# Attention scores computed per head and 64 tokens in quarters of the TensorE array

### What is the reference?

```python
B, S, _ = state.shape                     # 32, 512, 512; context is 32, 77, 512
xs = layernorm(state, ln_gamma, ln_beta)
xc = layernorm(context, ln_gamma, ln_beta)
q = split_heads(xs @ Wq + bq)             # 16 heads of 64
k = split_heads(xc @ Wk + bk)
v = split_heads(xc @ Wv + bv)
scores = jnp.einsum('bhqd,bhkd->bhqk', q, k) * scale
attn = jax.nn.softmax(scores, axis=-1)
o = jnp.einsum('bhqk,bhkd->bhqd', attn, v)
out = o.transpose(0, 2, 1, 3).reshape(B, S, 1024) @ Wo + bo + state
```

### Which lines change?

The keys are copied into `k_s` without zero blocks, both heads by one copy: head 0 in partitions 0 to 63, head 1 in 64 to 127, 77 columns each. A 128-token tile of a pair is computed by four matmuls: per head (64 rows of the array) and per 64 tokens (64 columns of the array), each with a 64x64 stationary and 77 moving columns. A score bank now holds one head for all 512 tokens, and the views of maxima, sums and probabilities follow that. The waits of the scores (queries, keys, all exponentials of the pair before) move ahead of the last chunk of the query projection that precedes the scores. One unit of the output projection moves from the step with p = 7 to that with p = 6. At the end of the last batch these waits stand between output units.

```diff
-    for a in range(2):
-        rows, cols = slice(a * DH, (a + 1) * DH), slice(a * KEYS, (a + 1) * KEYS)
...
-        nc.vector.tensor_copy(k_s[rows, pairs, cols], k_in[rows, pairs]).then_inc(keys_ready, 1)
+    nc.vector.tensor_copy(k_s[:, pairs, :], k_in[:, pairs]).then_inc(keys_ready, 1)
...
-OUT_UNITS = {3: UNITS[0:5], 4: UNITS[5:10], 5: UNITS[10:15], 6: UNITS[15:16], 7: UNITS[16:25], 0: UNITS[25:32]}
+OUT_UNITS = {3: UNITS[0:5], 4: UNITS[5:10], 5: UNITS[10:15], 6: UNITS[15:17], 7: UNITS[17:25], 0: UNITS[25:32]}
...
 for c in range(DC):
+    if score and c == DC - 1:
+        scores_may_begin(*score)
     mm = three_passes(nc, ps_proj[Q_BANK[p]][:, :], (wq_s[:, 0, c, cols], wq_s[:, 1, c, cols]),
                       (x_s[:, 0, c, :], x_s[:, 1, c, :]), c == 0, c == DC - 1)
...
-def scores(b, p, first):
+def scores_may_begin(b, p, first):
     j = PAIRS * b + p
     pe.wait_ge(q_ready, j + 1)
...
+    if not (first and p == 0):
+        pe.wait_ge(exp_ready, 2 * j)
+
+def scores(b, p):
     for t in range(QT):
-        h = t // 2
-        if t % 2 == 0 and not (first and p == 0):
-            pe.wait_ge(exp_ready, 2 * j + h - 1)
-        mm = nc.tensor.matmul(ps_s[h][:, (t % 2) * W2:(t % 2 + 1) * W2], query_tile(p, t),
-                              k_s[:, p, :], start=True, stop=True)
-        if t % 2 == 1:
-            mm.then_inc(scores_ready, 1)
+        for a in range(2):
+            head = slice(a * DH, (a + 1) * DH)
+            for c in range(2):
+                toks = slice(c * DH, (c + 1) * DH)
+                mm = nc.tensor.matmul(ps_s[a][toks, t * KEYS:(t + 1) * KEYS], query_tile(p, t)[head, toks],
+                                      k_s[head, p, :], start=True, stop=True)
+            if t == QT - 1:
+                mm.then_inc(scores_ready, 1)
```

More of the change, by code:

```diff
@@ L168, in x_low, with project_first_queries @@
                           ALU.subtract).then_inc(done, 1)
-def project_first_queries(nc, pe, g, bank, b):
+def project_first_queries(nc, pe, g, bank, b, before_last=None):
     DC, wq_s, x_s = g["DC"], g["wq_s"], g["x_s"]
@@ L175, in project_first_queries @@
         pe.wait_ge(g["x_split_g"] if c < DC // 2 else g["x_split_v"], DC // 2 * b + c % 2 + 1)
+        if before_last and c == DC - 1:
+            before_last()
         mm = three_passes(nc, bank[:, :], (wq_s[:, 0, c, 0:P], wq_s[:, 1, c, 0:P]),
@@ L584, in attend @@
         q_s = sb(st, "q_s", [P, 2, S])
-        k_s = sb(st, "k_s", [P, PAIRS, W2])
+        k_s = sb(st, "k_s", [P, PAIRS, KEYS])
         v_r = sb(st, "v_r", [P, KB, PAIRS, 2, DH])
@@ L591, in attend @@
         bo_b = sb(st, "bo_b", [P, D])
-        neg_max = sb(st, "neg_max", [P, 2, QT, 2])
-        sums = sb(st, "sums", [P, 2, QT, 2])
-        recip = sb(st, "recip", [P, 2, QT, 2])
+        neg_max = sb(st, "neg_max", [P, 2, 2, QT])
+        sums = sb(st, "sums", [P, 2, 2, QT])
+        recip = sb(st, "recip", [P, 2, 2, QT])
         ps_proj = [banks[0], banks[1]]
@@ L601, in attend @@
         v_loaded = sem("v_loaded")
-        keys_zeroed = sem("keys_zeroed")
         values_zeroed = sem("values_zeroed")
@@ L663, in batch @@
                 if not last:
-                    sp.wait_ge(keys_ready, 4 * b + 4)
+                    sp.wait_ge(keys_ready, 2 * b + 2)
                     load_keys(sp, g, next_key)
@@ L692, in divide @@
                 for h in range(2):
-                    pr = prob[:, p % 2, 2 * h:2 * h + 2].rearrange("p t a k -> p (t a) k")[:, :, 0:KEYS]
-                    rc = recip[:, p % 2, 2 * h:2 * h + 2].rearrange("p t a -> p (t a)")
+                    pr = prob[:, p % 2, :, h, 0:KEYS]
+                    rc = recip[:, p % 2, h]
                     pool.wait_ge(recip_ready, 2 * (PAIRS * b + p) + h + 1)
-                    pool.tensor_tensor(pr, pr, rc[:, :, None].to_broadcast([P, 4, KEYS]), ALU.mult).then_inc(probs_ready, 1)
-            pool.memset(k_s[:, :, :], 0.0).then_inc(keys_zeroed, 1)
+                    pool.tensor_tensor(pr, pr, rc[:, :, None].to_broadcast([P, QT, KEYS]), ALU.mult).then_inc(probs_ready, 1)
             pool.memset(v_r[:, KB - 1], 0.0).then_inc(values_zeroed, 1)
@@ L733, in copy_keys @@
                 pairs = slice(0, KEYS_EARLY) if part == 0 else slice(KEYS_EARLY, PAIRS)
-                for a in range(2):
-                    rows, cols = slice(a * DH, (a + 1) * DH), slice(a * KEYS, (a + 1) * KEYS)
-                    dve.wait_ge(k_loaded, 16 * (b + 1))
-                    if used is not None:
-                        dve.wait_ge(scores_ready, used)
-                    nc.vector.tensor_copy(k_s[rows, pairs, cols], k_in[rows, pairs]).then_inc(keys_ready, 1)
+                dve.wait_ge(k_loaded, 16 * (b + 1))
+                if used is not None:
+                    dve.wait_ge(scores_ready, used)
+                nc.vector.tensor_copy(k_s[:, pairs, :], k_in[:, pairs]).then_inc(keys_ready, 1)
             def maxima(b, p):
@@ L743, in maxima @@
                     dve.wait_ge(scores_ready, 2 * (PAIRS * b + p) + h + 1)
-                    nc.vector.tensor_reduce(neg_max[:, p % 2, 2 * h:2 * h + 2, :].rearrange("p t a -> p (t a)"),
-                                            ps_s[h][:, 0:2 * W2].rearrange("p (t k) -> p t k", k=KEYS),
+                    nc.vector.tensor_reduce(neg_max[:, p % 2, h], ps_s[h][:, 0:QT * KEYS].rearrange("p (t k) -> p t k", k=KEYS),
                                             AX_X, ALU.max, negate=True).then_inc(max_ready, 1)
@@ L758, in reciprocals @@
                     dve.wait_ge(exp_ready, 2 * (PAIRS * b + p) + h + 1)
-                    nc.vector.reciprocal(recip[:, p % 2, 2 * h:2 * h + 2, :], sums[:, p % 2, 2 * h:2 * h + 2, :]).then_inc(recip_ready, 1)
+                    nc.vector.reciprocal(recip[:, p % 2, h], sums[:, p % 2, h]).then_inc(recip_ready, 1)
             def output_low(b, half):
@@ L776, in add_residual @@
                 nc.vector.tensor_tensor(o_out[:, t % 2, :], ps_o[t][:, :], x_bo[:, t, :], ALU.add).then_inc(out_ready, 1)
-            dve.wait_ge(keys_zeroed, 1)
             copy_keys(0, 0, None)
@@ L854, in exponentials @@
                     act.wait_ge(max_ready, 2 * j + h + 1)
[L855 to L859, removed]
+                    for t in range(QT):
+                        last = nc.scalar.activation(prob[:, p % 2, t, h, 0:KEYS], ps_s[h][:, t * KEYS:(t + 1) * KEYS], ACT.Exp,
+                                                    bias=neg_max[:, p % 2, h, t:t + 1],
+                                                    accum_out=sums[:, p % 2, h, t:t + 1])
                     last.then_inc(exp_ready, 1)
@@ L902, in transpose_x, with project_queries @@
                 last.then_inc(x_transposed, 1)
-            def project_queries(b, p, first):
+            def project_queries(b, p, first, score):
                 if p == 0:
                     pe.wait_ge(xT_ready, DC * (b + 1))
-                    return project_first_queries(nc, pe, g, ps_proj[0], b)
+                    return project_first_queries(nc, pe, g, ps_proj[0], b, lambda: scores_may_begin(*score))
                 if p == 1 and not first:
@@ L924, in scores @@
                 if p == 0:
-                    pe.wait_ge(keys_ready, 4 * b + 2)
+                    pe.wait_ge(keys_ready, 2 * b + 1)
                 if p == KEYS_EARLY:
-                    pe.wait_ge(keys_ready, 4 * b + 4)
+                    pe.wait_ge(keys_ready, 2 * b + 2)
+                if not (first and p == 0):
+                    pe.wait_ge(exp_ready, 2 * j)
+            def scores(b, p):
                 for t in range(QT):
-                    h = t // 2
-                    if t % 2 == 0 and not (first and p == 0):
-                        pe.wait_ge(exp_ready, 2 * j + h - 1)
-                    mm = nc.tensor.matmul(ps_s[h][:, (t % 2) * W2:(t % 2 + 1) * W2], query_tile(p, t),
-                                          k_s[:, p, :], start=True, stop=True)
-                    if t % 2 == 1:
-                        mm.then_inc(scores_ready, 1)
+                    for a in range(2):
[6 more added lines that the diff above has]
+                            mm.then_inc(scores_ready, 1)
             def weigh_values(b, half, first):
@@ L971, in batch @@
                     one = None if past == 0 and p < 1 else (b - (p < 1), (p - 1) % PAIRS)
+                    score = one and (*one, past == 0)
                     if p < 7 and not (past == 0 and p == 0):
-                        project_queries(b, p, past == 0)
+                        project_queries(b, p, past == 0, score)
                     if one:
-                        scores(*one, past == 0)
+                        scores(*one)
                     if 3 <= p < 3 + DC and not last:
@@ L984, in batch @@
                     if p == 6:
-                        project_queries(b, 7, past == 0)
+                        project_queries(b, 7, past == 0, (b, 6, past == 0))
             batch(0, 0, False)
@@ L991, in _ @@
             batch(B - 1, 2, True)
```

(7 more changed lines are left out.)

### What does the profiler show before the change?

One profiled execution on the slowest core, in us unless ns is written; L12 is line 12 of the kernel. 1 busy time (PEld: TensorE's weight loads), 2 busy tenths in 40 slices (PEclk: granted clock), 3 DMA queues, 4 the chain that ended last, 5 costly groups with the idle time before them and its releaser, 6 DMA issues.

```text
span 2257.3 us, 58975 instructions
## 1 busy us (share of the span) xinstructions
PE 2212.5 (98%) x22032; PEld 1858.0 (82%) x22032; DVE 1251.7 (55%) x2696; ACT 1028.9 (46%) x4735; POOL 694.3 (31%) x793
## 2 busy tenths in 40 slices
PE   6999889999999999999999999999999999999998
PEld 5888678888888888888888888888888888888886
DVE  7333365555565555656555556556565555555642
ACT  3222154444554544545444545445454444454541
POOL 2000133333332333333333333233333333333321
PEclk9999999999999999999999999999999999999999
DMA  7342322322222322232232222333323222222221
GB/s 247 109 132 106 106 65 67 83 67 71 83 61 79 84 84 84 79 84 76 69 84 62 76 75 69 79 84 84 84 79 84 72 73 81 63 79 69 75 56 53
DMA packets 114308, 187.07 MB, mean 83 GB/s; under 512 B 42208, under 2 KB 42208, under 8 KB 114272
## 3 DMA queue, kind: packets, MB, share of 16 engines
q1 hardware_dynamic: 105632, 165.59, 26.5%
q10 hardware_dynamic: 8640, 20.98, 2.4%
HBM read 132.00 MB, written 54.53 MB: 83 GB/s over the span
## 4 chain that ended last, share of the span: by engine, by line
PE 86%; DVE 1%; ACT 0%; POOL 0%; DMA 0%; issue 0%; DVEq 0%; POOLq 0%; SPq 0%
PE bank L38 22%; PE bank L39 21%; PE bank L40 21%; PE bank L932 12%; PE bank L952 8%; PE bank L900 2%; ACT prob L857 0%; DMA x_in<-in_x 0%; DVE o_s L766 0%; DVE x_stats L128 0%; POOL x_s L167 0%; POOL prob L696 0%; POOL x_rstd L146 0%; ACT o_s L867 0%; DVE x_n L153 0%
## 5 line engine op out<-in xcount | busy, mean ns | idle before, releaser
L696 POOL TENSOR_TENSOR prob<-prob,recip 128x308 f32<-128x308 f32 x512 | 389.4, 776 | 1209.2 <-DVE recip L759 1209.2
L857 ACT ACTIVATE prob<-bank,neg_max 128x77 f32<-128x77 f32 x2048 | 633.7, 336 | 168.2 <-DVE neg_max L744 168.2
L844 ACT ACTIVATE q_s<-bank,bq_c 128x512 f32<-128x512 f32 x256 | 176.0, 688 | 821.0 <-PE bank L40 791.7
L744 DVE TENSOR_REDUCE neg_max<-bank 128x4 f32<-128x308 f32 x512 | 241.8, 478 | 525.6 <-PE bank L932 515.7
L857 ACT ACTIVATION_READ_ACCUMULATOR prob<-bank,neg_max 128x1 f32 x2048 | 441.1, 215 | 0.0
L38 PE MATMUL bank<-wo_s,o_s 128*128 128x512 f32 x1024 | 422.7, 413 | 1.5 <-DVE o_s L766 1.5
L38 PE MATMUL bank<-x_s,wq_s 128*128 128x512 f32 x1024 | 415.2, 406 | 7.7 <-POOL x_s L167 7.4
L39 PE MATMUL bank<-x_s,wq_s 128*128 128x512 f32 x1024 | 408.3, 399 | 0.0
L40 PE MATMUL bank<-x_s,wq_s 128*128 128x512 f32 x1024 | 407.5, 398 | 0.0
L39 PE MATMUL bank<-wo_s,o_s 128*128 128x512 f32 x1024 | 405.5, 396 | 0.0
L40 PE MATMUL bank<-wo_s,o_s 128*128 128x512 f32 x1024 | 405.3, 396 | 0.0
(11 more groups left out here) (79 smaller groups left out, 2069.8 us busy)
## 6 DMA issues: line engine op xcount, KB each, us to landing
x_in<-in_x SPq DMA_DIRECT2D x32, 1024.0 KB, 5.6
v_r<-v_scratch SPq DMA_DIRECT2D x128, 256.0 KB
x_bo<-in_x SPq DMA_DIRECT2D x32, 1024.0 KB, 5.8
out<-o_out SPq DMA_DIRECT2D x128, 256.0 KB, 2.1
v_scratch<-v_st ACTq DMA_DIRECT2D x20, 512.0 KB, 3.6
k_scratch<-k_st ACTq DMA_DIRECT2D x40, 256.0 KB, 2.0
k_in<-k_scratch SPq DMA_DIRECT2D x32, 308.0 KB, 3.2
v_r<-v_scratch SPq DMA_DIRECT2D x128, 52.0 KB
```

The source lines that it names most:

```text
L696: pool.tensor_tensor(pr, pr, rc[:, :, None].to_broadcast([P, 4, KEYS]), ALU.mult).then_inc(probs_ready, 1)
L744: nc.vector.tensor_reduce(neg_max[:, p % 2, 2 * h:2 * h + 2, :].rearrange("p t a -> p (t a)"), ps_s[h][:, 0:2 * W2].rearrange("p (t k) -> ...
L844: nc.scalar.activation(q_s[:, p % 2, :].rearrange("d (t q i) -> d q t i", t=QT, q=QUADS), ps_proj[Q_BANK[p]][:, :].rearrange("d (q t i) -> ...
L857: last = nc.scalar.activation(prob[:, p % 2, t, a, 0:KEYS], ps_s[h][:, n * KEYS:(n + 1) * KEYS], ACT.Exp, bias=neg_max[:, p % 2, t, a:a + ...
```

### How fast was the old version?

| what | us |
|---|---|
| median of 3 runs (lowest to highest) | 2258.55 (2256.15 to 2260.57) |
| profiled execution, its own time | 2259.39 |
| its span | 2257.3 |
| PE busy | 2212.5 (98%) |
| PEld busy | 1858.0 (82%) |
| DVE busy | 1251.7 (55%) |
| ACT busy | 1028.9 (46%) |
| POOL busy | 694.3 (31%) |
| chain that ended last: share of PE | 86% |
| of it, scores matmul (L932) | 12% |
| of it, value matmul (L952) | 8% |

### Did it help?

Run time went up by 1.8%.

The kernel with the change took 2295.54 us (median of 4, 2294.49 to 2313.72) against 2258.64 us before: ratio 1.0183, 95% interval 1.0132 to 1.0234. It is slower by 37 us, where a gain of 90 us was forecast. Three of the four executions lie within 2 us of each other; the fourth, 2313.72 us, ran at a granted clock of 0.975 and widens the interval. The profiled execution took 2296.19 us, its span 2294.4 us; the mean granted clock of TensorE went from 0.994 to 0.983.

A forecast was written before the change was run, and what follows sets the result against it. The prediction took TensorE, busy for 98% of the span, as the bound. A saving of 0.35 us per pair over 256 pairs, 90 us, off 2258.64 us gave 2168 us, between 2125 and 2212.

The forecast's parts named there:

- scores in quarters are cheaper: Scores matmul on TensorE: a pair falls from 1.05 us by 0.24 to 0.53, taken as 0.35, 90 us in all.
- streaming: Scores of a pair: if the array's quarters run at once, 8 x 77 columns at 0.85 ns take 0.52 us.
- the loss per instruction: Scores of a pair: about 12 ns lost on each small-tile instruction, as in the value matmul, making 0.62 us per pair.
- the slower way out of the tiles: First full-width matmul after tiles: 0.43 us against the usual 0.24, so 0.19 more, making 0.81 us per pair.
- this cost counts nearly in full: TensorE, 98% busy: what a pair's scores cost it counts nearly in full in the kernel's time, 256 times.
- the earlier waits cost little: Score waits ahead of the projection's last chunk: exponentials end early enough, some 2.5 us remain, so little cost.
- The way to the other side: Scores: quarters sharing array rows take turns, streaming stays 1.05 us, plus 0.19 per pair: 49 us, 2307 us; slower's chance 0.06.

### Why was the prediction wrong?

**Main cause.** The change makes TensorE's loop over the batches 1734 instructions long, where it had 1350, and at that length the chip fetches the loop anew in every pass. The instruction queue moved 284 packets (4.65 MB) against 26 (0.43 MB). The fetch comes late once a pass and leaves TensorE without instructions: 71.0 us of holes. Behind 15 of the 29 holes the granted clock falls to the lower of its two levels, 1.2 GHz: after a hole of 3.17 us it averaged 0.56 over the next 3.9 us, matmuls taking 0.43 us instead of 0.23. The mean clock of 0.983 against 0.994 is worth about 2294 x 0.011 = 25 us, an estimate. Length alone does it: the kernel before, with nothing but idle waits added in that loop up to 1734 instructions, took 2529.7 us with 279 packets; with the same waits up to 1493 instructions it took 2257.6 us with 26, as without them (2256.8).

**That scores in quarters are cheaper: right, at the upper end of the cost.** Forecast were 0.52 us per pair for streaming, 0.62 with the loss per instruction and 0.81 with the slower way out of the tiles. Measured: 0.69 us, and behind it 0.15 us more in each of four transposes per batch (0.59 against 0.44) and 0.19 us in two matmuls, 0.98 per batch or 0.12 per pair: 0.81 in all. The gain is 256 x (1.05 - 0.81) = 61 us, not 90. With 256 other instructions taken out of the loop (a third of the value weighing, 62 us of work) the changed kernel took 2149.3 us without refetch, which puts the gain at about 57 us net of some 4 us for the earlier waits. So the mechanism that was forecast is there; its size was taken at 0.35 us a pair and is 0.24.

**That this cost counts nearly in full: the step that failed.** The prediction argued from TensorE being 98% busy that whatever the scores save there comes off the time. It counted the 32 instructions of a pair only by their time on the array. It didn't ask where 384 more instructions in each pass come from, and so put the supply of instructions at nothing without a reason: a row of the page before (26 instruction packets in the whole run) showed that the loop was not fetched again, and nothing showed that a longer one would not be. The sum that was missing: -61 us from the scores, +71 of holes, +25 of clock, about +4 for the waits, together +39; measured are +37.

**That the earlier waits cost little: right.** The kernel before with only those waits moved, and the output unit, took 2261.75 us, 0.17% more (0.07 to 0.26%).

**The way to the other side: near in its time by luck, wrong in its cause.** It said that quarters which share rows of the array take turns, for 2307 us against the measured 2295.5. They don't: 32 instructions in 0.69 us are 21.6 ns each, a third of the 65.5 ns that one streams. What does take turns are two halves of 64 rows that span all columns: with 64x128 tiles for the scores, 16 instructions took 1.05 us, 65.6 ns each, and that kernel 2283.6 us without any refetch.

**Why late, and not just more fetching.** Each of the 29 holes ended 1.2 to 1.6 us after a packet of the instruction queue had ended, so what TensorE lacked were instructions. Most of the delay goes with other traffic on the DMA engines: the hole lay under the load of the residual (DMA share 0.74, 217 GB/s) and ended as that fell to 0.02. With that load, and the one of the keys behind it, issued later the hole shrank from about 2.5 to 0.4 us, a new one of 1.5 us opened some 10 us later under the loads of the keys and values, and the time fell to 2272.0 us. The 0.4 us that stayed had no data traffic over them, nor in the 2 us ahead (DMA share 0.00), so even then the fetch didn't quite keep pace. The dense stretch just ahead, 192 value matmuls in 2.91 us after 32 in 0.69, uses instructions up fastest; that this is why the hole stands there is argued, not tried. Open are also the exact length at which refetching begins, and whether it depends on where the body starts.

The Trainium skill, "Runtime: NRT & Kernel Launch", section "Instruction fetch mechanics", says that instructions come in 16 KiB blocks and that "Branching breaks sequential prefetch", with a stall before the target of a branch where that has to be fetched. The trace agrees on the blocks, since 258 further packets with 4.22 MB are 16.4 KB each, and on a refetch in every pass; but the hole stands 16.1 us behind the first matmul after the jump, and not at it. The same section of the Trainium skill gives TensorE room for 2048 instructions; here a loop of 1734 was refetched, so the measured bound is lower. The Trainium skill, "TensorEngine Tiling (Array Packing)", section "Tiling Modes", says that a change of tiling mode drains the engine; the 0.15 to 0.19 us behind the tiles fit that, though no run here shows that the drain is what they are.

### What carries over to other kernels?

Where a kernel loops, a change that multiplies instructions has a price that no busy time shows: count the loop's instructions before and after, and look in the profile after for more packets of the instruction queue (26 in the whole run at 1350 and at 1493 instructions, 284 at 1734) and for idle time put down to "issue" at a place without a wait. If the loop must be that long, moving a large load away from the hole helps in part (holding one of 1 MB back, and the one queued behind it, won 24 us here, and a second hole opened); taking 256 other instructions out of the loop removed the holes. Smaller tiles need both: they must truly run at once (21.6 ns per instruction in quarters, 65.6 in halves), and their count must fit.

### What did the runs show of the hardware that was not expected?

- A loop body of 1493 TensorE instructions was not fetched again between passes (26 packets in the whole run); one of 1734 was, with about 9 packets per pass (258 / 28), 16.4 KB each.
- Data traffic delays the refetch: with a 1 MB load held back, the hole under it shrank from about 2.5 to 0.4 us, and another of 1.5 us opened under later loads. With no data moving (DMA share 0.00), 0.4 us remained.
- A hole of 3.17 us lowered TensorE's clock to 0.56 over the next 3.9 us. After one of 2.48 us in the next pass, matmuls kept taking 0.24 us; after one of 2.40 us in the pass behind that, they took 0.43. The hole's length alone doesn't decide: the clock fell behind one of 1.87 us and stayed up behind one of 2.77.
- Two 64x128 tiles did not overlap (65.6 ns per instruction of 77 columns), while four of 64x64 did (21.6 ns).
